# Sixteen-head attention stage, front: where the copies and the normalisation of the later token groups run

## What was changed

VectorE copies only units 0 and 1 out of PSUM. ScalarE copies units 2 to 7, each between its squares and its values; TensorE's waits for free banks follow. VectorE keeps the sums of squares of all groups, one reciprocal for groups 1 to 3 and the zeroing of a bank; these last two now stand behind the fourth K eviction. The Newton step of groups 1 to 3 (`norms`, step "r") and their normalisation (step "n") are events of GpSimd in the static list. The cost table of `stage_order` is altered too, and so is the list that it makes. The declarations of two semaphores are left out below.

```diff
@@ -7,7 +7,7 @@
 
 def stage_order(CH):
 
-    V_SPARE, FIRST = 1.2, 3.0
+    V_SPARE, FIRST = 1.2, 0.0
     LAND, SEM, TURN, PER = 0.17, 0.07, 0.10, 1 / 2400
     NR, NS, NPB = 4, 3, 8
     a_units = [(n, k, h, c) for n, (g, q) in enumerate(CH) for k in range(4 * q, 4 * q + 4) for h in range(4) for c in range(q + 1)]
...
@@ -18,13 +18,13 @@
     v_last = {n: sum(4 * q + 4 for g, q in CH[:n + 1]) - 1 for n in range(len(CH))}
     half0 = max(n for n, c in enumerate(CH) if c[0] < 2)
     sched, pend = [], []
-    rows, pe, dve, act, pool, packed = [0.0, 0.0], 0.0, 0.0, 0.0, 0.0, 128
+    rows, pe, dve, act, pool, packed = [0.0, 0.0], 0.0, 0.0, 0.0, 8.0, 128
     ring, rings, sbank, slots, acc = [0.0] * NR, 0, [0.0] * NS, [0.0] * NPB, 0.0
     maxed, ready, filled = {}, [], []
     na = ns = nv = nt = tables = 0
     stacked = {0: FIRST}
-    work = [(g, step) for g in (1, 2, 3) for step in ("k", "add", "q", "c1", "s1", "c2", "s2")]
-    cost = {"k": 1.27, "add": 1.27, "q": 1.27, "c1": 1.6, "s1": 2.45, "c2": 1.6, "s2": 2.45, "t": 1.3}
+    work = [(1, "r")] + [(g, step) for g in (1, 2, 3) for step in ("n", "k", "add", "q", "c1", "s1", "c2", "s2")]
+    cost = {"r": 4.0, "n": 2.4, "k": 1.27, "add": 1.27, "q": 1.27, "c1": 1.04, "s1": 2.13, "c2": 1.04, "s2": 2.13, "t": 1.3}
 
     def issue(t, d, halves, mode):
         nonlocal pe, packed
...
@@ -108,8 +108,9 @@
         elif ev == "T":
             end = issue(t, 0.5, (0, 1), 128)
             if nt < 8 and nt % 2:
-                dve = max(dve, end) + 1.07
+                dve = max(dve, end) + 0.7
                 filled.append(dve + SEM)
+                dve += 3.0 if nt == 7 else 0.0
             else:
                 act = max(act, end) + 1.0
                 filled.append(act + SEM)
...
@@ -642,11 +645,30 @@
             pool.wait_ge(s_m_weigh, 1)
             add_rope(0)
 
+            def norms():
+
+                rn_, nt, ms = mrn[:, 1:], mnt[:, 1:], mss[:, 1:]
+                pool.wait_ge(s_m_recip, 1)
+                nc.gpsimd.tensor_tensor(nt, rn_, rn_, ALU.mult).then_inc(s_m_newton, 1)
+                pool.wait_ge(s_m_newton, 1)
+                nc.gpsimd.tensor_tensor(nt, nt, ms, ALU.mult).then_inc(s_m_newton, 1)
+                pool.wait_ge(s_m_newton, 2)
+                nc.gpsimd.tensor_scalar(nt, nt, -0.5, 1.5, ALU.mult, ALU.add).then_inc(s_m_newton, 1)
+                pool.wait_ge(s_m_newton, 3)
+                nc.gpsimd.tensor_tensor(rn_, rn_, nt, ALU.mult).then_inc(s_m_newton, 1)
+
             def side(g, step):
 
                 done = 2 + 3 * (g - 1)
                 rest, first, second = parts_of(g)
-                if step == "k":
+                if step == "r":
+                    norms()
+                elif step == "n":
+                    pool.wait_ge(s_m_newton, 4)
+                    v = mqkg[:, g, :, 0:2 * SW].rearrange("p t (h d) -> p t h d", d=HD)
+                    r = mrn[:, g].rearrange("p (t h) -> p t h", t=G)
+                    nc.gpsimd.tensor_tensor(v, v, r.unsqueeze(3).to_broadcast([P, G, 2 * MH, HD]), ALU.mult).then_inc(s_m_normed, 1)
+                elif step == "k":
                     pool.wait_ge(s_m_normed, g + 1)
                     weigh(g, 1)
                 elif step == "add":
...
@@ -865,6 +887,8 @@
                     act.wait_ge(s_m_ms, g - 1)
                 b = proj_bank[u]
                 sc.activation(msq[:, g % 2, t:t + 2], banks[:, b:b + 2, 0:2 * SW], ACT.Square)
+                if u > 1:
+                    sc.copy(mqkg[:, g, t:t + 2], banks[:, b:b + 2, 0:3 * SW])
                 sc.copy(vv[:, G * g + t:G * g + t + 2, :, 0:HD], banks[:, b:b + 2, 3 * SW:].rearrange("p t (h d) -> p t h d", h=MH)).then_inc(s_m_sq, 1)
 
             def root(lo, hi):
...
@@ -1209,9 +1233,7 @@
                 q = mqkg[:, 0, :, 0:SW]
                 dve.wait_ge(s_m_normed, 1)
                 link(ve.tensor_tensor(q, q, wqk[:, 0].unsqueeze(1).to_broadcast([P, G, SW]), ALU.mult))
-                qkg_copy(4)
-                qkg_copy(5)
-                mean_square(2)
+                mean_square(1)
                 dve.wait_ge(s_stk_zero, 2)
                 dve.wait_ge(s_m_weigh, 2)
                 ve.tensor_copy(first, rest).then_inc(s_m_part, 1)
...
@@ -1225,19 +1247,11 @@
             qkg_copy(0)
             qkg_copy(1)
             mean_square(0)
-            qkg_copy(2)
             inverse(0, 1, 1)
             normalise(0)
-            qkg_copy(3)
-            mean_square(1)
             parts0()
-            qkg_copy(6)
-            qkg_copy(7)
+            mean_square(2)
             mean_square(3)
-            ve.memset(psum[BC], 0.0).then_inc(s_c_zero, 1)
-            inverse(1, NG, 2)
-            for g in range(1, NG):
-                normalise(g)
 
             for ev, n in sched:
                 if ev == "A":
...
@@ -1248,6 +1262,10 @@
                 elif ev == "K" and n < G:
                     dve.wait_ge(s_m_KT, n + 1)
                     ve.tensor_copy(stacks[:, :, 0, :, n * P:(n + 1) * P], psum[ring_bank[ev, n]].bitcast(bf16).rearrange("p (b c t) -> p b c t", b=2, c=4)).then_inc(s_m_k0, 1)
+                    if n == G - 1:
+                        dve.wait_ge(s_m_sd, 2)
+                        ve.reciprocal(mrn[:, 1:], msd[:, 1:]).then_inc(s_m_recip, 1)
+                        ve.memset(psum[BC], 0.0).then_inc(s_c_zero, 1)
                 elif ev == "P":
                     g, q = CH[n]
                     dve.wait_ge(s_a_max, a_last[n] + 1)
...
@@ -1503,8 +1521,10 @@
 
                 g, t = u // 2, 2 * (u % 2)
                 pe.wait_ge(s_m_yTev, g + 1)
-                if u > 2:
+                if 2 < u < 5:
                     pe.wait_ge(s_m_qkg, u - 2)
+                if u > 4:
+                    pe.wait_ge(s_m_sq, u - 2)
                 for i in range(2):
                     last = te.matmul(psum[proj_bank[u] + i], yT[:, g % 2, (t + i) * P:(t + i + 1) * P], bd[:], start=True, stop=True)
                 last.then_inc(s_m_proj, 1)
...
@@ -1520,7 +1540,8 @@
             for u in range(4, 8):
                 project(u)
             pe.wait_ge(s_m_yTev, NG)
-            pe.wait_ge(s_m_qkg, 2 * NG)
+            pe.wait_ge(s_m_sq, 2 * NG)
+            pe.wait_ge(s_m_qkg, 2)
             tiles = 0
             for ev, n in sched:
                 if ev in ("Q", "K"):
```

More of the change, by code:

```diff
@@ L298, in macaron_kernel @@
         s_m_k0 = sem("m_k0")
+        s_m_recip = sem("m_recip")
+        s_m_newton = sem("m_newton")
         s_stk_zero = sem("stk_zero")
```

## What the kernel has to compute

```python
x = x + 0.5 * ffn(layernorm(x))
x = x + attn(layernorm(x))            # the 16-head stage
x = x + 0.5 * ffn(layernorm(x))

def attn(x):                          # per head, width 8
    q_c = (xh @ W_DQ.T) @ W_UQ.T
    q_n = q_c * rsqrt(mean(q_c**2) + EPS) * q_norm_w
    q   = concat([q_n, q_n @ W_QR.T])
    kv  = (xh @ W_DKV.T) @ W_UKV.T    # k_c and v_c
    k_n = k_c * rsqrt(mean(k_c**2) + EPS) * k_norm_w
    k   = concat([k_n, xh @ W_KR.T])
    return softmax_causal(q @ k.T * HD**-0.5) @ v_c @ W_O.T
```

## Baseline

| | before |
|---|---|
| median of 3 runs | 1361.05 us (1360.94 to 1361.13) |
| profiled execution, its own time | 1358.24 us |
| its span | 1356.5 us |
| TensorE matmul busy | 1204.8 us (89%) |
| VectorE (DVE) busy | 1152.2 us (85%) |
| ScalarE (ACT) busy | 994.3 us (73%) |
| GpSimd (POOL) busy | 652.9 us (48%) |

### Its profile

How to read it: one execution, slowest core, us unless ns; L and a number is a source line. 1 busy time by engine, 2 the same in 40 slices (tenths; PEclk the granted TensorE clock), 3 DMA queues, 4 the chain that set the end, 5 groups by cost and what they waited for, 6 DMA issues and landing times. The chain is left out here.

```text
span 1356.5 us, 27499 instructions
## 1 busy us (share of the span) xinstructions
PE 1204.8 (89%) x9402; PEld 721.0 (53%) x9402; DVE 1152.2 (85%) x2249; ACT 994.3 (73%) x2717; POOL 652.9 (48%) x796
## 2 busy tenths in 40 slices
PE   3999998999996679898999999986899989899998
PEld 2667665676764354333333333321667666676765
DVE  7999987999977869689889999843899987999985
ACT  2889864999961555885878778884789883899972
POOL 4767644677634057321011332234767652777641
PEclk9999999999998768898999999996899999999999
DMA  7000000000000000000000100000000000000001
GB/s 227 1 2 2 1 1 1 1 2 1 1 1 5 1 2 2 1 2 1 1 2 1 64 2 2 2 2 1 1 1 1 2 1 1 1 1 1 2 2 31
DMA packets 12113, 12.90 MB, mean 10 GB/s; under 512 B 3133, under 2 KB 11175, under 8 KB 11719
## 3 DMA queue, kind: packets, MB, share of 16 engines
q1 hardware_dynamic: 11911, 11.02, 2.5%
q0 software_dynamic: 64, 0.13, 0.1%
HBM read 9.90 MB, written 1.05 MB: 8 GB/s over the span
## 5 line engine op out<-in xcount | busy, mean ns | idle before, releaser
L1247 DVE TENSOR_REDUCE arena<-banks 128x1 f32<-128x512 f32 (+3 forms) x640 | 344.0, 603 | 52.4 <-PE banks L1556 28.8
L918 ACT ACTIVATE arena<-banks 128x512 f32<-128x512 f32 (+3 forms) x640 | 294.1, 543 | 76.4 <-PE banks L1584 75.6
L574 POOL TENSOR_TENSOR arena<-arena,nhalf 128x16 f32<-128x16 f32 x64 | 187.4, 2928 | 5.3
L748 ACT ACTIVATE arena<-banks,arena 128x128 f32<-128x128 f32 x512 | 180.2, 378 | 12.2 <-DVE arena L1011 10.7
L1556 PE MATMUL banks<-arena 64*128 64x512 bf16 (+3 forms) x640 | 175.0, 371 | 11.3 <-DVE arena L1247 4.2
L1584 PE MATMUL banks<-arena 64*128 64x512 bf16 (+3 forms) x640 | 169.6, 363 | 17.2 <-DMA arena<-arena 9.4
L567 POOL TENSOR_TENSOR arena<-arena 128x512 f32<-128x512 f32 x64 | 82.0, 1281 | 190.7 <-DVE arena L984 190.7
L685 POOL TENSOR_SCALAR_AFFINE_SELECT arena<-arena 128x128 f32<-128x128 f32 x256 | 70.8, 294 | 210.2 <-ACT arena L918 206.3
L1600 PE MATMUL banks<-arena 128*16 128x512 f32 (+3 forms) x1280 | 152.6, 549 | 2.0 <-POOL arena L685 1.6
L1305 PEld LDWEIGHTS banks<-arena 128*128 128x128 f32 x1024 | 138.1, 195 | 4.8
L1305 PE MATMUL banks<-arena 128*128 128x128 f32 x1024 | 138.5, 278 | 0.0
(11 more groups left out here) (179 smaller groups left out, 2496.1 us busy)
## 6 DMA issues: line engine op xcount, KB each, us to landing
arena<-c_rot SPq DMA_DIRECT2D x1, 2048.0 KB, 8.6
wqkv<-L_ffn_wqkv SPq DMA_DIRECT2D x2, 768.0 KB, 6.8
arena<-c_rot SPq DMA_DIRECT2D x1, 1536.0 KB, 8.6
xm<-L_attn_x SPq DMA_DIRECT2D x2, 512.0 KB, 4.8
arena<-arena SPq DMA_DIRECT2D x64, 3.0 KB
out<-xm SPq DMA_DIRECT2D x4, 256.0 KB, 2.3
w<-L_ffn_w SPq DMA_DIRECT2D x2, 341.0 KB
arena<-c_rot SPq DMA_DIRECT2D x1, 512.0 KB, 5.6
```

What stands on the lines that cost most here:

```text
L574: nc.gpsimd.tensor_tensor(rn[:, i % 2], ss[:, i % 2], nhalf[:, 0:16], ALU.pow).then_inc(s_qk_rnorm, 1)
L748: last = sc.activation(prob[:, w, p, :], psum[5 + w][:, p * P:(p + 1) * P], ACT.Exp, bias=nm[:, w, p:p + 1], accum_out=sm[:, w, p:p + 1])
L918: sc.activation(pb[:, n % 8, 0:w], psum[psB[n % 3]][:, 0:w], ACT.Exp).then_inc(s_b_exp, 1)
L1247: ve.tensor_reduce(mpart[:, 4 * CH[ch][0] + h, k, c:c + 1], psum[ring_bank[ev, n]][:, 0:w], AX.X, ALU.max).then_inc(s_a_max, 1)
```

## Measured

Run time went up by 0.78%.

The changed kernel takes 1371.64 us (median of 6 runs, 1370.83 to 1372.6) against 1361.05 us. The ratio is 1.0078 with a 95% interval of 1.0065 to 1.0091: slower by 0.8%, where 1354.5 us was forecast.

The account below looks back on a forecast made before the run. VectorE was taken as the bound at the front of the 16-head stage. About 8 us won there, less 1.5 us for GpSimd, left about 6.5 us net: 1354.5 us, range 1349 to 1359.5.

Parts of the forecast that it names:

- The front: Start of the 16-head stage: first stack about 5 us earlier, transposes 11 us earlier, first score reductions about 8 us earlier.
- the 64 transposes: TensorE behind the first stack: at the pace of the first 40 they take 7.1 us, ending near 469.5.
- the longer side of that chain: First group's chain: ScalarE, given six copies, becomes longer than VectorE; first stack at about 462.3 us instead of 467.5.
- GpSimd's toll: Behind the front: nearly 11 us of new GpSimd work makes maxima and masks queue longer, giving back 1.5 us.
- carried to the end because the later stages are unchanged: Stages behind the front: the net gain of about 6.5 us reaches the kernel's end.
- The strongest way to the other side: All 11 us on GpSimd precede maxima and masks, against 8 us won: about 1364 us; slower by over 0.2% had 0.1.

## Review

### Why the prediction was wrong

Below, a chunk's maxima are ready when VectorE has done the last of its score reductions, and its output comes behind its exponentials.

- **The front, borne out.** It was said that taking the later groups' copies out of the first group's chain would bring the first stack from 467.5 to 462.3 us, end the transposes at 469.5 and start the score reductions about 8 us sooner. Measured: 462.7, 468.1 and 9.6 us. Of the gain, some 1.9 us (an estimate) are luck: the 64 transposes took 5.2 us instead of the 7.1 forecast, at a granted clock of 0.83 where the kernel before had 0.50. ScalarE became the longer side of that chain, as said: VectorE's last split ended at 459.1 us and ScalarE's spread at 462.7.
- **The size of GpSimd's toll, too small.** Its new work was put at nearly 11 us and the loss from it at 1.5 us. The work was close (four Newton operations of 0.51 to 0.99 us and three products of 1.96 us, 9.2 us). With the new work in the list of before, which is what the forecast had assumed, the toll was 5.8 us: the lead over the kernel before was 9.5 us when the first chunk's maxima were ready and 3.7 us at the second's, because GpSimd finished three of the second group's four split steps, until 485.6 us, before it split maxima that were ready at 478.7, and TensorE waited 5.7 us for them. That this kernel took 1354.8 us, next to the forecast of 1354.5, is partly luck, as a larger front (9.5 us) and a larger toll (5.8 us) partly cancelled. In the changed kernel the toll was not paid: the lead was still 9.8 us at the second maxima.
- **The step that failed: "carried to the end because the later stages are unchanged".** The diff also changes the cost table from which the static list is made, and the forecast took the list of the stretch behind the front as it was. It let the second group's last split end at 491.7 us, as before. It ended at 521.98.
- **The main cause** is that new list. It places the second group's steps from the weight of the keys on, its transposes and hence all of the fourth chunk's reductions behind the last exponentials of the first three chunks. Before, VectorE did 31 of these 32 reductions beside the exponentials, between the third chunk's maxima and its output, in a stretch of 18.5 us where it was busy for 17.3; after, this stretch was still 18.4 us long and VectorE was busy for 1.9. Then it waited 12.5 us for the late splits and transposes before the reductions began. Third and fourth maxima moved from 20.0 to 56.7 us apart; the kernel went from 17.0 us ahead to 19.7 us behind. About 10 us came back between the fifth and the sixth maxima (28.6 us instead of 38.6), where the changed kernel had the fourth group's splits and transposes already done, and its profiled execution ended 12.9 us later.
- **What shows it.** The changed kernel's work with the old list took 1354.8 us, 5 us less than before; the old work with the new list took 1380.9 us. With the new work in the old list and only 29 of the fourth chunk's score products and reductions put behind the exponentials, it took 1368.6 us, 13.75 us more. In the changed kernel, moving the second group's splits up without the reductions left the time as it was (1371.0 us): TensorE no longer waited for them, but they held up the exponentials. So the list is shown as the cause, and the lost overlap as enough for most of it; how the 36.7 us by which third and fourth maxima moved apart, and what came back, divide among the list's other moves stays open.
- **The strongest way to the other side** was named as GpSimd's load ahead of maxima and masks, at 1364 us. The side was right and the mechanism was not: the same load in the old list gives a gain.

Why the rule lists the steps so late can be read from the program. A step is listed only when GpSimd is modelled to be free at TensorE's present time, and every masked exponential moves its modelled end past that time. Two more steps for the second group, the first not before 8 us, pushed the remaining ones beyond the point where exponentials begin. Either alone is enough: when the rule is given back only the start at 0 us, or only the two steps without cost, it still lists the second group's last split behind all 48 exponentials of the first three chunks, and with both it lists it ahead of them. Letting the rule look 4 us ahead, with nothing else altered, brought 1361.3 us, with a list that was not a good one either; so at least 10.3 us of the changed kernel's time lie in its list.

GpSimd had idle time for these steps, 3.70 us ahead of the second chunk's maxima alone, and could not take them out of turn. The Trainium skill, "PSUM — Partial Sum Buffer", section "Engine vs sequencer instructions", calls the queues of ScalarE, VectorE and GpSimd strict FIFO; the trace agrees, with the weight of the second group's keys at 511.55 us behind masks that came first in the list, although its input was ready at 481.74.

The Trainium skill, "Perfetto Trace Analysis", section "Optimization Strategy", says that stretches with different most-contended engines may gain from being interleaved. The runs agree with a number: with the new work in the old list, undoing such an interleaving alone, of the fourth chunk's score reductions with the exponentials before them, cost 13.75 us.

### What to carry to other kernels

Where a cost table makes the order of the queues, a change of the table is a change of the kernel: print the list before and after, and follow one item that crosses engines through both, before any gain is carried to the end. Judge work moved to a half-idle engine by the place it gets in that engine's queue, and by what waits behind it, more than by its duration. To tell order from load, run the new work in the old list and the old work in the new list.

### What the runs showed of the hardware that was not expected

The stretch from the third chunk's maxima to its output, that is its and the earlier chunks' remaining exponentials, masks and value products, took 18.4 to 18.5 us with 31 reductions of VectorE in it (the kernel before, and the new work in the old list) and with none (the changed kernel, and the old work in the new list). TensorE was busy for 17.3 us of it in the kernel before and for 14.4 in the changed one, both at a granted clock of 1.00 (2.4 GHz). Neither ScalarE (12.3 and 13.5 us) nor GpSimd (12.0 and 12.7 us) was full in it. That suggests a chain from exponential to mask to value product as its length; no run took that chain apart. About 15 us of VectorE's work fit beside it without lengthening it.

The 64 transposes behind the first stack were forecast at the pace of the kernel before, 7.1 us, and took 5.2. The granted clock was 0.50 (1.2 GHz) from 467 to 481 us of the kernel before, and 0.83, a mean over the two levels, from 463 to 472 us of the changed one. TensorE had idled 5.54 us and 6.97 us ahead of them; what kept the clock up in the second case no run here shows.
